# Two-layer graph attention on one core: VectorE's combines, first maxima and half of its turns in operations of 1024 columns

### Which function is being tuned?

```python
def _layer(x, cooccur, wq, bq, wk, bk, wv, bv, scale):
    q = x @ wq.T + bq
    k = x @ wk.T + bk
    v = x @ wv.T + bv
    att = softmax(einsum('ac,bc->ab', q, k) * scale, axis=-1)
    att = att + cooccur
    return relu(att @ v)

h = _layer(x, adj, wq0, ..., bv0, scale) + (x @ wres.T + bres)
h = _layer(h, adj, wq1, ..., bv1, scale) + h
return layernorm(x + h)                # over the last axis
```

### What does the change do?

The combine runs as two operations of 1024 columns, and each raises the count of combined chunks by two. The maximum of the first two banks is one operation of 1024 columns, which waits until both are scored, so `chunk_max` has three columns. Tiles of even groups, where the pieces of a tile lie side by side in `turned`, are turned in two operations of 1024, each raising the count of pieces by two; tiles of odd groups are turned in four, as before.

```diff
-        chunk_max = sb("chunk_max", [P, 2, CHUNKS])
+        chunk_max = sb("chunk_max", [P, 2, CHUNKS - 1])
...
+            def max_first_half(n):
+                dve.wait_ge(scored, n * CHUNKS + 2)
+                nc.vector.reduce_max(chunk_max[:, n % 2, 0:1], psum[:, 0:2].rearrange("p j n -> p (j n)"), AX.X)\
+                    .then_inc(chunk_maxed, 1)
+
             def max_chunk(n, c):
                 dve.wait_ge(scored, n * CHUNKS + c + 1)
-                nc.vector.reduce_max(chunk_max[:, n % 2, c:c + 1], psum[:, c, :], AX.X).then_inc(chunk_maxed, 1)
+                nc.vector.reduce_max(chunk_max[:, n % 2, c - 1:c], psum[:, c, :], AX.X).then_inc(chunk_maxed, 1)
...
-                dve.wait_ge(chunk_maxed, (n + 1) * CHUNKS)
+                dve.wait_ge(chunk_maxed, (n + 1) * (CHUNKS - 1))
...
             def combine(n):
...
-                for c in range(CHUNKS):
-                    at = slice(c * BANK, (c + 1) * BANK)
+                for half in range(2):
+                    at = slice(2 * half * BANK, 2 * (half + 1) * BANK)
                     nc.vector.scalar_tensor_tensor(mix[:, n % SLOTS, at], probs[:, at], inv_sum[:, n % 2:n % 2 + 1],
-                                                   mix[:, n % SLOTS, at], ALU.mult, ALU.add).then_inc(combined, 1)
+                                                   mix[:, n % SLOTS, at], ALU.mult, ALU.add).then_inc(combined, 2)
...
             def turn_tile(n):
...
+                if gg % 2 == 0:
+
+                    for half in range(2):
+                        at = slice(2 * half * P, 2 * (half + 1) * P)
+                        nc.vector.transpose(turned[:, k, 2 * half:2 * half + 2].rearrange("p q (j i c) -> p (q j) i c", j=QUARTER, i=BANDS),
+                                            bands[:, n % SLOTS, :, at].rearrange("p i (j c) -> p j i c", c=BAND))\
+                            .then_inc(tile_turned, 2)
+                    return
                 for q in range(GROUP):
...
             def find_max(n):
-                for c in range(CHUNKS):
+                max_first_half(n)
+                for c in range(2, CHUNKS):
                     max_chunk(n, c)
                 max_row(n)
...
-            for c in range(CHUNKS - 1):
-                max_chunk(TILES, c)
+            max_first_half(TILES)
+            max_chunk(TILES, 2)
```

### Where does the old version spend its time?

One profiled execution on the slowest core, in us unless ns is written; L12 is line 12 of the kernel. 1 busy time (PEld: TensorE's weight loads), 2 busy tenths in 40 slices (PEclk: granted clock), 3 DMA queues, 4 the chain that ended last, 5 costly groups with the idle time before them and its releaser, 6 DMA issues.

```text
span 492.1 us, 6195 instructions
## 1 busy us (share of the span) xinstructions
PE 455.3 (93%) x2028; PEld 370.5 (75%) x2028; DVE 348.2 (71%) x630; ACT 260.3 (53%) x406; POOL 156.5 (32%) x139
## 2 busy tenths in 40 slices
PE   6999979999999999987999997999999999986991
PEld 6788868877888888865787875778888888764781
DVE  3646789764777778884525778886879889685744
ACT  5436645556556666774414654656556565464430
POOL 2100000443444444454520000153554454454451
PEclk9899989999999999999999997999999999989896
DMA  8908888876679888877000888878788886887312
GB/s 277 218 3 232 197 257 233 220 207 152 181 201 228 219 228 239 224 224 182 0 1 0 219 229 239 246 207 244 220 235 234 249 228 180 244 233 210 92 33 53
DMA packets 45633, 92.52 MB, mean 188 GB/s; under 512 B 9885, under 2 KB 15905, under 8 KB 41505
## 3 DMA queue, kind: packets, MB, share of 16 engines
q1 hardware_dynamic: 44384, 91.53, 68.6%
q10 hardware_dynamic: 1152, 0.60, 0.5%
q0 software_dynamic: 64, 0.00, 0.0%
HBM read 64.82 MB, written 27.26 MB: 187 GB/s over the span
## 4 chain that ended last, share of the span: by engine, by line
PE 51%; DVE 20%; DMA 12%; ACT 7%; SPq 4%; issue 4%; POOL 0%; POOLq 0%; DVEq 0%; ACTq 0%
PE psum L959 19%; PE psum L939 19%; DMA band_scratch<-mix 7%; DVE turned L665 6%; PE psum L919 5%; DVE chunk_max L622 5%; DVE mix L644 4%; DMA bands<-band_scratch 4%; ACT probs L424 3%; SPq L225 3%; ACT bands L433 3%; PE psum L909 3%; PE psum L892 2%; PE psum L923 2%; DMA turned<-wk0T 1%
## 5 line engine op out<-in xcount | busy, mean ns | idle before, releaser
L299 POOL TENSOR_TENSOR ring<-turned,ring 128x512 fp32r<-128x512 f32 x112 | 143.3, 1308 | 307.0 <-ACT ring L418 307.0
L939 PE MATMUL psum<-x_hl,q_hl 128*128 128x512 f32 x768 | 186.6, 399 | 8.5 <-ACT probs L424 8.5
L959 PE MATMUL psum<-ring,v_hl 128*128 128x512 f32 x768 | 183.4, 396 | 8.5 <-ACT ring L418 7.6
L939 PEld LDWEIGHTS psum<-x_hl,q_hl 128*128 128x128 f32 x768 | 147.4, 193 | 41.1 <-issue 10.1
L959 PEld LDWEIGHTS psum<-ring,v_hl 128*128 128x128 f32 x768 | 145.3, 191 | 42.0 <-ACT ring L418 6.1
L424 ACT ACTIVATE probs<-psum,exp_bias 128x2048 f32<-128x2048 f32 x32 | 63.1, 1971 | 95.4 <-DVE exp_bias L632 95.4
L433 ACT ACTIVATE bands<-mix 32x512 f32<-32x512 f32 x128 | 80.4, 628 | 26.7 <-DVE mix L644 24.4
L622 DVE TENSOR_REDUCE chunk_max<-psum 128x1 f32<-128x512 f32 x128 | 81.8, 679 | 17.0 <-PE psum L939 16.9
L644 DVE SCALAR_TENSOR_TENSOR mix<-probs,inv_sum,mix 128x512 f32<-128x512 f32 x128 | 87.7, 748 | 1.4 <-DVE inv_sum L637 0.3
L418 ACT ACTIVATE ring<-turned 128x512 fp32r<-128x512 f32 x128 | 72.3, 622 | 27.8 <-PE psum L959 18.9
L665 DVE STREAM_TRANSPOSE turned<-bands 128x512 f32<-128x512 f32 x128 | 79.5, 679 | 10.1 <-issue 7.8
(11 more groups left out here) (67 smaller groups left out, 187.5 us busy)
## 6 DMA issues: line engine op xcount, KB each, us to landing
mix<-adj SPq DMA_DIRECT2D x128, 256.0 KB, 5.5
band_scratch<-mix SPq DMA_DIRECT2D x64, 192.0 KB, 4.2
bands<-band_scratch SPq DMA_DIRECT2D x64, 192.0 KB, 2.9
band_scratch<-mix SPq DMA_DIRECT2D x64, 128.0 KB, 3.8
bands<-band_scratch SPq DMA_DIRECT2D x64, 128.0 KB, 2.8
band_scratch<-mix SPq DMA_DIRECT2D x64, 64.0 KB, 3.9
bands<-band_scratch SPq DMA_DIRECT2D x64, 64.0 KB, 2.7
turned<-x_columns SPq DMA_DIRECT2D x4, 512.0 KB, 7.5
```

What stands on the lines that cost most here:

```text
L299: pool.tensor_tensor(ring_block(jj, 1), turned_block(jj), ring_block(jj, 0).bitcast(F32), ALU.subtract).then_inc(pool_lo, 1)
L939: ins = nc.tensor.matmul(psum[:, c, :], q_hl[:, gg % 2, a, jc, t * P:(t + 1) * P], x_hl[:, b, jc, c * BANK:(c + 1) * BANK], start=(i == 0 ...
L959: ins = nc.tensor.matmul(z_ps[:, cc, :], v_hl[:, a, j, cc * P:(cc + 1) * P], ring[:, jj % RING, b], start=(j == 0 and b == 0 and a == 0), ...
```

### What were the times without the change?

| | |
|---|---|
| median of 3 runs | 493.36 us |
| profiled execution | 493.92 us |
| its span | 492.1 us |
| granted TensorE clock, mean | 0.968 |
| PE busy | 455.3 us (93%) |
| PEld busy | 370.5 us (75%) |
| DVE busy | 348.2 us (71%) |
| ACT busy | 260.3 us (53%) |
| POOL busy | 156.5 us (32%) |

### What was predicted before the run?

The prediction took TensorE to bound the kernel, busy 455.3 of 492.1 us. From 493.4 us it subtracted 2 for shorter waits and added 1 for the later first release, giving about 492.6 us, range 489.5 to 496.0.

### What happened to the run time?

The edit cost 0.68% of the run time.

The changed kernel took 496.34 us (median of 20 runs, 494.38 to 498.37) against 493.01 us for the kernel before, measured alongside (20 runs, 489.6 to 496.62): a ratio of 1.0068, 95% interval 1.0046 to 1.009. It is slower by about 3.3 us. The profiled execution after took 495.84 us, its span was 494.0 us and its mean granted clock 0.958 (before 493.92, 492.1 and 0.968).

The account below looks back on a forecast made before the run.

Parts of the forecast that it names:

- the gain of 2 us: TensorE's waits for the exponential where maxima run late: six or so would lose 0.3 to 0.5 us each, about 2 us.
- the price of 1 us: ScalarE's high parts behind its own copies: later first release costs 0.5 us about four times, 2 us worst, half likely.
- The change acts only through TensorE's waits: TensorE's two loops: its work stays untouched, so the change acts only through their waits, 17.0 us in all.
- About 0.14 us saved for each merged pair, 18 us of VectorE's time: VectorE's maxima, combine and turns: 0.42 or 0.70 us saved per tile, about 18 of 348.2 us over 32 tiles.
- The strongest way to a slower end, near 497 us: Combine's first release: coming later, it also delays writes to DRAM and bands, so turns wait in most stretches; near 497 us.

### Why was the prediction wrong?

The prediction was 492.6 us with a range of 489.5 to 496.0; measured were 496.34 us. Two terms of its sum failed: the gain of 2 us, of which no run shows a part that is clear of zero, and the price of 1 us, which came to at least twice that.

**The main cause:** ScalarE may start its own copies (of the bands of a combined tile that stay on their partitions) only when the first part of that tile is released. With two operations of 1024 the release comes about 0.5 us later, and in four of the 32 tiles TensorE waits for work that stands behind those copies. With the combine put back to four operations in just those four tiles, 2, 15, 18 and 31, the changed kernel stood at 0.9989 of the time of the kernel before (0.9958 to 1.0021), where the whole change has 1.0068 (1.0046 to 1.009). With ScalarE's wait alone made coarse in those four tiles of the kernel before, and every operation as it was, the ratio was 1.0076 (1.0043 to 1.0108).

- **The change acts only through TensorE's waits: held in the main.** VectorE lost 10.1 us of work and the kernel still became slower. But TensorE's busy time was 455.3 us before and 456.4 after, for the same 2028 matmuls, at a mean granted clock of 0.968 and 0.958. In this pair of traces 1.1 of the 1.9 us between the spans thus lie in TensorE's busy time and 0.8 in its idle time, and the prediction had no term for the clock.
- **About 0.14 us saved for each merged pair, 18 us of VectorE's time: too high.** 10.1 us were saved. The fault was to take an average length as the cost of one in a row: a maximum of 512 averages 0.679 us, but operations in a row overlap, so the four turns of a tile took 2.48 us together and two of 1024 took 2.37, 0.055 us a pair. Maxima in a row took 2.47 us as four and 2.41 with one pair merged, 0.06 us. The four combines took 2.74 us and the two 2.48, 0.13 us a pair. The Trainium skill (Advanced Engine Details and Errata, The Read-Write Bubble) says that memory latency shows between instructions and recommends tiles of 512 or 1024; the trace agrees that a wider operation saves something, 0.13 us where that was most.
- **Shorter VectorE operations shorten TensorE's waits for the exponential and give back about 2 us: failed.** With the maxima and turns merged and the combine as before, the ratio was 1.0011 (0.9978 to 1.0044), and with all of it merged but the combine of the four tiles it was 0.9989 (0.9958 to 1.0021): half a us of gain, which is not clear of zero. One such wait, of 0.49 us, did vanish. But the longest of them, 2.82 us ahead of the scores at 300.93 us, is not ended by VectorE's own speed: the maxima before it stand behind the queries that ScalarE copies out after its own copies. It grew to 3.25 us. It was counted on the side of the gain and belonged to the price.
- **The later first release costs 0.5 us at each of about four places where TensorE waits for ScalarE's high parts, 2 us at worst, and half of that is likely: the mechanism and the 0.5 us were right, the halving was the mis-sized term, and the count of four was luck.** TensorE is already waiting at these places, so nearly the whole 0.5 us showed in its start. From the exponential to TensorE's start behind it the four places grew by 0.50, 0.59, 0.43 and 0.92 us, 2.44 in sum, against the 1 us that the prediction counted. Of the last, 0.40 us came from normalisations ahead of the reciprocal. Only two of the four (tiles 15 and 31) are waits for high parts; at tile 2 TensorE waited for the second layer's weights and at tile 18 for the exponential. By the ratios the price is larger still: from 0.9989 with four releases in these tiles to 1.0068 with two is some 3.9 us, an estimate from two sets of runs, each against the kernel before.
- **The strongest way to a slower end, near 497 us, is that the writes to DRAM start later: near in its number, but not this way.** With SyncE's writes alone made to wait for pairs, the ratio was 1.0008 (0.9982 to 1.0034).

What stays open is how the four later starts become the 3.3 us of the medians: they add up to 2.44 us, and the 0.50 us of tile 2 was made up by tile 15 in the traces. TensorE's lower clock may account for the rest. Its mean over the runs was 0.957 to 0.960 in the changed kernel and in three kernels with only the release made late, and 0.962 to 0.969 in all others. In the trace of the kernel with ScalarE late in four tiles the clock stood at 0.55 from 72 to 76 us; the kernel before and the changed kernel both had 1.00 there, so this stretch explains nothing of the changed kernel's loss. No run isolated this. The Trainium skill (TensorE: Matmul & The Clock Gate, Part 1: The HAM clock gate) has the same two levels, 1.2 and 2.4 GHz, and names idleness as what leads to the lower; the trace agrees in that the 0.55 is near the lower level and stands behind a wait of 2.19 us, where the kernel before had 1.54. It also says that the number of slow matmuls at a kernel's start varies from run to run of one kernel; here the mean clock of the changed kernel varied over 20 runs, from 0.944 to 0.970.

### What carries over to other kernels?

An operation that is merged releases its first part later, and that price is paid where a consumer already waits and the bottleneck engine waits for that consumer. Before merging, look for the places where the bottleneck engine stands idle, and follow each wait back past the engine that it names: a delay on that chain showed here nearly in full, and 10.1 us of work saved on VectorE brought no gain that could be measured. Keep operations fine in the few stages that have such a chain; to try whether release or width matters, move the counts alone and leave the operations as they are.

### What did the hardware show that was not expected?

Merging two of VectorE's maxima over two PSUM banks saved little: where the maxima of a tile ran in a row, four of 512 took 2.47 us, and one of 1024 with two of 512 took 2.41 us. One alone averages 0.679 us, so four times that, 2.72 us, overstates the row. Over SBUF the combine saved 8.3 of 87.7 us, and two of 1024 took 2.48 us where four of 512 took 2.74. Operations in a row thus overlap, and a merged pair gave back 0.06 us in the maxima and 0.13 us in the combine.

TensorE's mean granted clock was lower in every kernel with a late release: over the runs it was 0.957 to 0.960 in the four kernels in which ScalarE's own copies start late (in all tiles or in four), and 0.962 to 0.969 in the kernel before and in the three others.
